# A two-layer graph network: bond parts handed from chunk tiles to TensorE's tile, and split again in the second layer

**Trace summary.** One profiled execution on the slowest core, in us unless ns is written; L12 is line 12 of the kernel. 1 busy time (PEld: TensorE's weight loads), 2 busy tenths in 40 slices (PEclk: granted clock), 3 DMA queues, 4 the chain that ended last, 5 costly groups with the idle time before them and its releaser, 6 DMA issues. The chain is left out here.

```text
span 1864.6 us, 39779 instructions
## 1 busy us (share of the span) xinstructions
PE 1605.3 (86%) x11550; PEld 1302.4 (70%) x11551; DVE 1408.6 (76%) x1644; ACT 1092.1 (59%) x1609; POOL 625.9 (34%) x529
## 2 busy tenths in 40 slices
PE   4287778887999999999999689999999999999674
PEld 3144445555999999999999556666666666666564
DVE  4166667777999999999999367777777677776794
ACT  4011111224999999999999246666666566666561
POOL 0233333000000000000000188888888888886000
PEclk9999899998999999999999689999999999999655
DMA  8598998773000000000000144444444444442000
GB/s 236 145 214 205 210 209 207 157 154 66 1 0 0 0 0 0 0 0 0 0 0 0 41 95 92 103 93 93 93 92 99 85 103 93 93 98 63 1 0 10
DMA packets 191477, 146.76 MB, mean 79 GB/s; under 512 B 151177, under 2 KB 174009, under 8 KB 191442
## 3 DMA queue, kind: packets, MB, share of 16 engines
q1 hardware_dynamic: 103210, 97.22, 21.8%
q0 software_dynamic: 26928, 27.77, 7.6%
q10 hardware_dynamic: 61304, 21.35, 5.3%
HBM read 123.66 MB, written 22.09 MB: 78 GB/s over the span
## 5 line engine op out<-in xcount | busy, mean ns | idle before, releaser
L1116 PE MATMUL src_sums_ps<-src_place,src_masked 125*128 125x400 f32 x3200 | 581.9, 344 | 5.7 <-DVE src_place L1077 5.7
L1116 PEld LDWEIGHTS src_sums_ps<-src_place,src_masked 125*128 125x128 f32 x3200 | 581.6, 188 | 6.5 <-DVE src_masked L1070 6.4
L1360 POOL DMA_INDIRECT node_rows_m<-hidden_table,src_id_m x400 | 526.4, 1316 | 122.1 <-issue 114.8
L1381 DVE TENSOR_SCALAR pick_m<-index_m,consts_sb 128x1000 fp32r<-128x1000 int16 x550 | 428.0, 829 | 183.4 <-PE gather_ps_m L1512 171.2
L1512 PE MATMUL gather_ps_m<-pick_m,pair_parts 128*128 128x500 f32 x1300 | 389.2, 415 | 9.0 <-DVE pick_m L1381 9.0
L810 DVE SCALAR_TENSOR_TENSOR product_m<-near_m,consts_sb,spread_ps_m 128x1000 f32<-128x1000 uint8 x200 | 246.7, 1255 | 148.6 <-PE spread_ps_m L854 101.3
L1038 ACT ACTIVATE src_place<-node_iota,src_quarter_col 125x800 fp32r<-125x800 int16 x300 | 287.8, 960 | 52.2 <-PE src_sums_ps L1116 51.5
L1077 DVE TENSOR_SCALAR src_place<-node_iota,src_quarter_col 125x800 fp32r<-125x800 int16 x500 | 298.8, 631 | 10.0 <-PE src_sums_ps L1116 2.7
L1512 PEld LDWEIGHTS gather_ps_m<-pick_m,pair_parts 128*128 128x128 f32 x1300 | 223.9, 190 | 95.6 <-issue 45.4
L1044 ACT ACTIVATE src_place<-src_place 125x800 fp32r<-125x800 f32 x300 | 247.6, 857 | 0.0
L854 PE MATMUL spread_ps_m<-bonds_m,spread_close_sb 128*128 128x500 f32 x400 | 153.0, 467 | 103.7 <-DMA bonds_m<-bond_parts_dram 97.3
(11 more groups left out here) (139 smaller groups left out, 1373.6 us busy)
## 6 DMA issues: line engine op xcount, KB each, us to landing
table_rows_m<-edge_table ACTq DMA_DIRECT2D x400, 32.0 KB, 3.3
table_rows_m<-edge_table SPq DMA_DIRECT2D x400, 32.0 KB, 3.1
bonds_m<-bond_parts_dram SPq DMA_DIRECT2D x50, 250.0 KB, 3.7
near_m<-near_table SPq DMA_DIRECT2D x50, 250.0 KB, 3.9
index_m<-row_table SPq DMA_DIRECT2D x50, 250.0 KB
bond_m<-bond_parts_dram SPq DMA_DIRECT2D x100, 125.0 KB
bond_m<-bond_parts_dram SPq DMA_DIRECT2D x200, 62.5 KB
mask_m<-half_table SPq DMA_DIRECT2D x100, 125.0 KB, 3.1
```

The source lines that it names most:

```text
L1116: last = nc.tensor.matmul(sums_ps[:, a, b, 0:HALF_QUARTER], masked[:, slot, t, 2 * a:2 * a + 2, :].rearrange("p q c -> p (q c)"), place[:, ...
L1360: pool.indirect_dma_start(node_rows[:, slot, t, :], None, hidden_table, bass.IndirectOffsetOnAxis(src_id[:, at:at + 1], 0)).then_inc(rows_ ...
L1381: nc.vector.tensor_scalar(pick[:, pick_slot(h), :], index[:, slot, :], node_id[:, h:h + 1], None, ALU.is_equal).then_inc(pick_ready, 1)
```

**Old kernel.**

| what | before |
|---|---|
| PE busy | 1605.3 us (86%) |
| DVE busy | 1408.6 us (76%) |
| ACT busy | 1092.1 us (59%) |
| POOL busy | 625.9 us (34%) |
| DMA moved | 146.76 MB, mean 79 GB/s |
| DMA, 0 to 50 us and 50 to 100 us | 236 GB/s and 147 GB/s |
| message stage, first product to last | 83.4 to 440.6 us |
| sums by source, PE busy share | 1.00 of 470 to 1020 us |
| layer 1, 1100 to 1700 us: PE / DVE / ACT busy | 560.1 / 443.1 / 372.3 us of 600 |

**Task.**

```python
# layer 0
edge_mats   = (bond @ kernel + bias).reshape(E, 32, 32)
transformed = einsum('eij,ej->ei', edge_mats, x[dst])
x = layernorm(x + segment_sum(transformed, src))
# layer 1
m = relu(concat([x[src], bond]) @ W1.T + b1)
z = segment_sum(m, dst) / max(count(dst), 1)
x = layernorm(x + relu(z @ W2.T + b2))
```

**Modification.** Bond features also come as `bond_supers`, one row for each bond feature of each block. In the message stage GpSimd loads chunks of four blocks (64 rows x 1,000) for all 25 chunks, splits each into `chunk_parts`, and hands each block's 32 rows to `bonds` by a DMA from on-chip memory to on-chip memory; nothing is stored to or read from `bond_parts_dram`, which is gone, as are the early split and its stores in the preparation. The clearing of `bonds` moves from GpSimd to VectorE. Layer 1 loads the whole bond rows of both blocks (four copies), ScalarE copies them to the fast format, and VectorE subtracts for the lower 64 partitions. The loads of `node_iota` and `node_feats` are issued in the preparation, and waited for at the end of the message stage. `dst_col` is local to the preparation; the target stage loads `dst_cols` again for its `far` branch.

```diff
 # preparation
-                act.dma_start(early_whole[:, :], by_segment(bond_rows[:, 0:EARLY])).then_inc(early_loaded, 16)
-                act.wait_ge(early_loaded, 16)
-                nc.scalar.activation(early_high[:, :], early_whole[:, :], ACT.Copy).then_inc(early_split, 1)
...
-                pool.wait_ge(early_split, 1)
-                nc.gpsimd.tensor_tensor(early_low[:, :], early_whole[:, :], early_high[:, :], ALU.subtract).then_inc(early_split, 1)
...
-                sp.dma_start(by_segment(bond_parts_dram[0:BOND, 0:EARLY]), early_high[:, :].bitcast(F32)).then_inc(early_stored, 16)
-                sp.dma_start(by_segment(bond_parts_dram[BOND:, 0:EARLY]), early_low[:, :].bitcast(F32)).then_inc(early_stored, 16)
-                sp.dma_start(node_iota[:, :], node_row.partition_broadcast(EDGE_TILE)).then_inc(nodes_loaded, 16)
-                sp.dma_start(node_feats[:, :, :], x_nodes).then_inc(nodes_loaded, 16)
...
                 sp.wait_ge(rows_stored, 16 * (3 + 2 * HALVES))
-                sp.wait_ge(nodes_loaded, 32)
+                sp.dma_start(node_iota[:, :], node_row.partition_broadcast(EDGE_TILE)).then_inc(nodes_loaded, 16)
+                sp.dma_start(node_feats[:, :, :], x_nodes).then_inc(nodes_loaded, 16)
 # message stage: SyncE, VectorE, TensorE
-                if not early(s, EARLY_SUPERS) and pair == 0:
-                    sp.wait_ge(chunk_stored, s * (32 // CHUNK_SUPERS) - 32 * (EARLY_SUPERS // CHUNK_SUPERS - 1))
...
-                sp.dma_start(bonds[0:SPLIT * BOND, pair, :, :].rearrange("b s e -> b (s e)").bitcast(F32), bond_parts_dram[:, bass.ds(start, 2 * SUPER)]).then_inc(bond_loaded[pair], 16)
...
+            sp.wait_ge(nodes_loaded, 32)
+            nc.vector.memset(bonds[:, :, :].bitcast(F32), 1.0).then_inc(ones_set, 1)
...
-                pe.wait_ge(bond_loaded[slot // 2], rounds(s, slot) * 16)
+                pe.wait_ge(bond_loaded[slot], rounds(s, slot) * 16)
 # message stage: GpSimd
-            nc.gpsimd.memset(bonds[:, :, :, :].bitcast(F32), 0.0).then_inc(ones_set, 1)
...
+                pool.dma_start(chunk_whole[:, :], bond_supers[bass.ds(i * CHUNK_ROWS, CHUNK_ROWS), :]).then_inc(chunk_loaded, 16)
+
+            def split(i, half):
+                high, low = chunk_parts[:, half, 0, :], chunk_parts[:, half, 1, :]
                 pool.wait_ge(chunk_loaded, i * 16 + 16)
...
+                nc.gpsimd.tensor_copy(high, chunk_whole[:, :]).then_inc(high_done, 1)
                 pool.wait_ge(high_done, i + 1)
...
+                nc.gpsimd.tensor_tensor(low, chunk_whole[:, :], high, ALU.subtract).then_inc(low_done, 1)
                 pool.wait_ge(low_done, i + 1)
...
+            def hand_out(i, half):
+
+                for slot in range(CHUNK_SUPERS):
+                    rows = slice(slot * BOND, (slot + 1) * BOND)
+                    if not early(i, 1):
+                        pool.wait_ge(spread_done, (i * CHUNK_SUPERS + slot - TABLE_SLOTS + 1) * CLOSE_CHUNKS)
...
+                    pool.dma_start(bonds[0:SPLIT * BOND, slot, :].bitcast(F32), chunk_parts[rows, half, :, :].bitcast(F32)).then_inc(bond_loaded[slot], 16)
+
+            def body(i, half, more=True):
+                split(i, half)
                 if more:
                     load(i + 1)
-                for part, of in ((bond_parts_dram[0:BOND, :], chunk_high), (bond_parts_dram[BOND:, :], chunk_low)):
-                    pool.dma_start(by_segment(part[:, bass.ds(start, CHUNK)]), of[:, :].bitcast(F32)).then_inc(chunk_stored, 16)
+                hand_out(i, half)
 # layer 1: SyncE, GpSimd, VectorE, ScalarE, TensorE
-                    for at, of in BOND_COPIES:
-                        sp.dma_start(bond[at:at + of.shape[0], LOOKED_UP, slot, :].bitcast(F32), of[:, bass.ds(second, SUPER)]).then_inc(bond_loaded[LOOKED_UP][slot], 16)
+                    for copy in range(BOND_COPIES):
+                        sp.dma_start(bond_whole[copy * 2 * BOND:(copy + 1) * 2 * BOND, slot, :], bond_twins[:, bass.ds(row, BOND), :]).then_inc(bond_loaded[slot], 16)
...
-                nc.gpsimd.memset(bond[:, :, :, :].bitcast(F32), 0.0).then_inc(bond_cleared, 1)
...
+                def bond_low(s, slot):
+
+                    dve.wait_ge(bond_high, s + 1)
+                    low = bond[64:128, slot, :]
+                    nc.vector.tensor_tensor(low, bond_whole[64:128, slot, :], low, ALU.subtract).then_inc(bond_split, 1)
+
                 def body(s, slot):
 
                     dve.wait_ge(index_loaded[slot], times(s, slot) * 16)
                     for n, h in enumerate(VECTOR_PICKS):
+                        if n == 3:
+                            bond_low(s, slot)
...
+                def bond_parts(s, slot):
+
+                    act.wait_ge(bond_loaded[slot], times(s, slot) * 16 * BOND_COPIES)
+                    wait(act, hidden_done, (in_turn(PICKED, s - 2) + 1) * SUPER_GROUPS)
+                    nc.scalar.activation(bond[:, slot, :], bond_whole[:, slot, :], ACT.Copy).then_inc(bond_high, 1)
+
                 def body(s, slot):
+                    bond_parts(s, slot)
                     distance(s, slot, 0)
...
-                    pe.wait_ge(bond_loaded[kind][slot], times(s, slot) * 16 * len(BOND_COPIES))
-                    nc.tensor.matmul(hidden_ps[:, k, 0:GROUP], w1_edge_parts[:, :], bond[:, kind, slot, k * GROUP:(k + 1) * GROUP], start=True, stop=False,
+                    pe.wait_ge(bond_split, s + 1)
+                    nc.tensor.matmul(hidden_ps[:, k, 0:GROUP], w1_edge_parts[:, kind, :], bond[:, slot, k * GROUP:(k + 1) * GROUP], start=True, stop=False,
                                      skip_group_check=True)
```

More of the change, by code:

```diff
@@ L49 @@
 CLOSE_ROWS = CLOSE_CHUNKS * 128
-BONDS_AT = (48, 64, 0, 96)
-EARLY_SUPERS = 8
-BOND_SEGMENTS = 8
+BONDS_AT = (48, 64)
 EPS = 1e-5
@@ L139, in gnn_program @@
     is_near = sb(top, "is_near", [1, 1], I32)
+    nodes_loaded = sem("nodes_loaded")
     w1_node_parts = sb(top, "w1_node_parts", [128, SPLIT, 128], F32R)
-    w1_edge_parts = sb(top, "w1_edge_parts", [128, 128], F32R)
+    w1_edge_parts = sb(top, "w1_edge_parts", [128, 2, 128], F32R)
     spread_close_sb = sb(top, "spread_close_sb", [128, CLOSE_CHUNKS, 128], F32R)
@@ L245, in _ @@
                 sp.dma_start(rows_i[:, 0, :], by_prep(dst_rows)).then_inc(rows_loaded, 16)
+                sp.dma_start(starts[:, :], span_starts.partition_broadcast(PREP)).then_inc(rows_loaded, 16)
                 sp.dma_start(rows_i[:, 1, :], by_prep(src_rows)).then_inc(rows_loaded, 16)
-                sp.dma_start(starts[:, :], span_starts.partition_broadcast(PREP)).then_inc(rows_loaded, 16)
                 sp.dma_start(col_i[:, 0, :], src_cols).then_inc(cols_loaded, 16)
@@ L382, in _, with far_parts @@
                 step(v.tensor_tensor(w1_node_parts[:, 1, 0:HID], w_node_f[:, :], w1_node_parts[:, 0, 0:HID], ALU.subtract))
[L384 to L387, removed]
+                for i in range(4):
+                    rows = slice(i * 32, i * 32 + 32)
+                    if i % 2 == 0:
+                        step(v.tensor_copy(w1_edge_parts[rows, :, 0:HID], w_edge_high[rows, :, :]))
                     else:
-                        step(v.tensor_tensor(w1_edge_parts[rows, 0:HID], w_edge_f[rows, :], w_edge_high[rows, :], ALU.subtract))
+                        step(v.tensor_tensor(w1_edge_parts[rows, :, 0:HID], w_edge_f[rows, :, :], w_edge_high[rows, :, :], ALU.subtract))
     messages = sb(top, "messages", [EDGE_TILE, TILES, D], F32)
-    def far_parts(ctx, name, index, bond, bond_whole, turned, turned_ps, send_ps, spread_ps, index_loaded, bond_loaded, bond_stored, bond_cleared,
-                  bond_high, bond_split, slot_free, turned_done, turned_copied, send_done, send_copied, store_bonds, load_bonds, store_last_bonds, bond_low):
+    def far_parts(ctx, name, index, bond, bond_whole, turned, turned_ps, send_ps, spread_ps, index_loaded, bond_loaded, bond_cleared,
+                  bond_high, bond_split, slot_free, turned_done, turned_copied, send_done, send_copied, load_bonds, bond_low):
         POOL_PICKS = (0,)
@@ L450, in body @@
                     sp.wait_ge(bond_cleared, 1)
-                elif not (isinstance(s, int) and s < 2):
-                    store_bonds(sp, s, slot, before)
+                wait(sp, bond_split, s - 1)
                 sp.sem_inc(slot_free, 1)
@@ L496, in step @@
                 dve.wait_ge(pairs_made, made[0])
+            dve.wait_ge(nodes_loaded, 32)
             make_pairs(step, nc.vector)
@@ L681, in message_stage @@
         index_loaded = [sem(name(f"index_loaded{i}")) for i in range(2)]
-        bond_loaded = [sem(name(f"bond_loaded{i}")) for i in range(2)]
-        bond_stored = [sem(name(f"bond_stored{i}")) for i in range(2)]
+        bond_loaded = [sem(name(f"bond_loaded{i}")) for i in range(TABLE_SLOTS)]
         bond_cleared = sem(name("bond_cleared"))
@@ L692, in message_stage @@
         SUPER_TILES = SUPER_GROUPS * GROUP_TILES
```

(98 more changed lines are left out.)

37 lines of the change are left out of this document (8 added, 29 removed).

**Estimate beforehand.** VectorE was taken as the message stage's floor, with waiting above it, and GpSimd's gathers as nearly back to back in layer 1. 1864 - 47 (message stage) - 7 (preparation) + 4 (layer 1) = 1814 us, range 1778 to 1856.

**After the run.** The edit cost 8.4% of the run time.

The changed kernel took 2021.02 us (median of 4 runs, 2016.76 to 2027.98) against 1864.93 us (4 runs). The ratio is 1.084, with a 95% interval of 1.0806 to 1.0874: slower by some 156 us, where 50 us faster was forecast. The profiled execution took 2020.56 us, its span 2018.7 us.

What follows compares the result with a forecast made beforehand.

Steps and rivals of the forecast that it cites:

- Most of the added work hides: Layer 1: ScalarE's copy (1.04 us) and VectorE's subtraction (1.2 us) a pair mostly fit into waiting; net 4 us lost.
- The strongest way to the other side: Layer 1: subtraction behind ScalarE's late copy costs TensorE 75 us, message stage gains only 40: 1892 us; chance of slower 0.11.
- About 93 us of it is waiting: Message stage: of 3.57 us a block, all above VectorE's 2.64 us is waiting; TensorE waits 96.9 us for bond parts.
- 3.1 us a block, 47 us saved: Message stage: without the bond parts' DRAM load and stores, a block falls from 3.57 to 3.1 us, saving 47 us.
- The preparation, 7 us saved: Preparation: less early bond traffic and no wait for node loads save up to 13 us, 7 us after contention.
- GpSimd's removed clearing: Layer 1: without GpSimd's 3.4 us clearing its gathers start earlier; counted within the net 4 us lost.

**Why the prediction was wrong.**

**The main cause.** The change made the kernel slower by 156 us because of where the new subtraction stands in VectorE's order in layer 1. VectorE works through its instructions in order. Among them are the picks, comparisons that make the selection tiles of TensorE's gather matmuls, and behind six of them the mask product, which closes the gather of the pair before. Ahead of its fourth pick VectorE now waits for ScalarE's bond copy, which itself stands behind a copy that waits for TensorE's last transposes of the pair before. The picks and the mask product that TensorE needs next stand behind that wait. TensorE waited for VectorE twice in each pair, 1.05 and 1.63 us. The pair of blocks grew from 13.2 to 16.8 us, layer 1 from 662.0 to 837.5 us. With the subtraction moved behind the mask product and nothing else changed, layer 1 took 674.9 us and the kernel 1861.28 us, a ratio to the kernel before of 0.9962 (0.9946 to 0.9978).

**"Most of the added work hides" (4 us lost).** This is the step that failed. The prediction put ScalarE's copy (1.04 us) and VectorE's subtraction (1.2 us) of each pair against VectorE's idle time, 156.6 us over some 45 pairs, and let most of them hide there. That idle time was not free for any instruction: VectorE has six tiles for its picks; it ran ahead of TensorE and waited for these tiles to come free. An instruction that waits for something late spends this lead. The subtraction waits for ScalarE about 3 us a pair (116.5 us over 37), and the lead is gone. With both instructions cut to 8 of 1,000 columns but left in place, layer 1 still took 728.2 us: of the 175.5 us that the layer lost, 66 us stayed with the order, and 109 us went with the work in the chain. Had the work alone been the cause, it would have cost as much wherever it stood; with the subtraction moved, the layer was 12.9 us longer than before.

**The strongest way to the other side (1892 us)** was that the subtraction sits behind ScalarE's late copy in VectorE's order and TensorE loses 1.5 us a pair. That is the mechanism that ruled; the prediction gave it a chance of 0.11, and it cost 3.5 us a pair. The rows from 1100 to 1700 us add up to that. TensorE's two waits for VectorE are 2.7 us a pair (37.7 and 58.5 us over 36); its wait for the gathered rows, 0.9 us a pair before (39.7 us over 46), went. The rest is slower matmuls: the gather matmul went from 412 to 441 ns, the matmul after the wait from 388 to 562 ns and the one with the bond parts from 387 to 437 ns, which over 26, 4 and 4 of them is 1.7 us a pair. TensorE, which stood still before these matmuls, was granted less clock: in one pair 1.00 while it was busy 1.57 of 4 us, and 0.51 in the 3 us behind; the mean over 1300 to 1500 us was 0.91, between its levels of 1.2 and 2.4 GHz, where it had 0.99. The Trainium skill, "TensorE: Matmul & The Clock Gate", Part 1, says that the gate follows how busy TensorE has been recently; the trace agrees, with 0.99 to 1.00 and matmuls of 413 and 389 ns where the subtraction was moved. The chain could have been laid out from the code before the run: transposes, ScalarE's two copies, subtraction, three picks, mask product. In one pair it took 6.45 us from the start of the transposes to the matmuls behind the mask product.

**The rival of a lock between VectorE and GpSimd.** One could suspect that VectorE's added subtraction slows GpSimd's gathers. The Trainium skill, "SBUF — State Buffer", section "SBUF: two separate sides", says that an operation of VectorE with two inputs in on-chip memory can hold a port pair against a GpSimd operation that reads that memory. The trace shows almost no loss in the mean: a gather took 1316 ns before and 1325 ns after, 9 ns x 400 = 4 us in all. But the 48 gathers that began while the subtraction ran took 1.91 us on average, the other 352 took 1.25 us. One of each, after (start us, us, engine, line):

```profile
1302.80 1.20 DVE L1337 TENSOR_TENSOR bond_m<-bond_whole_m,bond_m 64x1000 fp32r<-64x1000 f32 x1 [3.04 <-ACT bond_m L1387]
...
1303.31 1.80 POOL L1319 DMA_INDIRECT node_rows_m<-hidden_table,src_id_m  x1 [0.30 <-issue]
...
1305.41 1.24 POOL L1319 DMA_INDIRECT node_rows_m<-hidden_table,src_id_m  x1 [0.30 <-issue]
```

In the changed kernel GpSimd stood waiting for TensorE for 172.4 us and TensorE no longer waited for the gathered rows, so this isn't what made the layer longer. With the subtraction moved GpSimd set the pace again, and its gathers took 537.1 us in all against 526.4 us before: 10.7 of the 12.9 us that the layer still lacked. Whether the subtraction itself lengthened them is not shown: picks ran in the same stretches, and the kernel before had 41 gathers of over 1.5 us, all beside picks.

**"About 93 us of it is waiting", of it 96.9 us for the bond parts.** The prediction took the message stage's waiting to be TensorE's waits for bond parts from DRAM. The row was misread. One wait of 44.3 us before the stage's first matmul is in it, so only 53 us were waits inside the stage. After, nothing of the kind is left inside the stage: the one wait for a hand-out is the first, 45.5 us. So that wait did go, but others grew nearly as much: inside the stage VectorE's waits for near rows went from 8.6 to 33.5 us and TensorE's for table rows from 5.5 to 29.5 us.

**"3.1 us a block, 47 us saved".** For the message stage the run gave 3.42 us a block and 15 us saved. The term that was mis-sized is the transfers: the prediction went by bytes (694 to 570 KB a block), but GpSimd's queue, now with the on-chip hand-outs, moved 11.6 bytes a nanosecond in each DMA engine, where it had moved 16.3, so the DMA engines' time fell only from 3.25 to 3.16 us a block. The near and table rows landed as late as before (4.3 against 4.1 us, and 3.5 to 3.7 against 3.4 us). With hand-outs of an eighth of the bytes the stage took 303.7 instead of 342.1 us, 3.04 us a block.

**"The preparation, 7 us saved".** The size was right: 6.0 us (first product at 77.3 instead of 83.4 us). Whether the removed early traffic made it was not tested.

**GpSimd's removed clearing**, 3.4 us at the start of layer 1, was to let its gathers start earlier. It gave nothing: the first gather now waits 3.4 us for the node numbers, and comes 4.3 us after GpSimd begins instead of 4.5.

**What to carry to other kernels.**

An engine's idle time is not room for any instruction. Before a new instruction goes into an engine's order, look up when its input comes, and what stands behind it that another engine wants; put it behind that, or where its input has long been there. A removed round trip through DRAM is counted by the time of its packets in the DMA engines, not by bytes alone, and the longest single wait of a row is subtracted before the row is used for a stage. When one wait of a stage goes, look which input comes next: here the waits moved on to the near and table rows.

**What the runs showed of the hardware.**

- A copy from on-chip memory to on-chip memory, 16 partitions to 32, cost the DMA engines more for a byte than GpSimd's loads and stores between DRAM and on-chip memory that it replaced: 377 ns for a mean packet of 4.4 KB (chunk loads among them) against 140 ns for 2.3 KB. With hand-outs of an eighth of the bytes GpSimd's queue took 5.3 instead of 16.3 us of DMA engine time a block for 83 instead of 190 KB; by this difference the hand-outs alone moved about 10 bytes a nanosecond (an estimate from the two traces).
- Gathers of GpSimd (indirect DMAs) that began while VectorE subtracted two on-chip tiles of 64x1000 took 1.91 us on average (48 of them), the other 352 took 1.25 us. Picks followed the subtraction within the same gathers, so the two are not told apart.
- Four loads of two groups of 16 rows of 4 KB (125 KB each) issued in a row on one queue seem to land only some 15 us after the first was issued. At the start of layer 1 they were issued from 1043.12 us and ScalarE's copy, which waited 19.36 us for them, began at 1058.55 us. With the copy half a pair earlier, ScalarE waited for loads issued from 1294.17 us until 1308.93 us. Which part of that is the transfer and which the queue was not tested.
